# Cross-attention of two heads at once: two row tiles, two float32r parts, three rotating bank pairs

**Profiler page.** How to read it: one execution, slowest core, us unless ns; L and a number is a source line. 1 busy time by engine, 2 the same in 40 slices (tenths; PEclk the granted TensorE clock), 3 DMA queues, 4 the chain that set the end, 5 groups by cost and what they waited for, 6 DMA issues and landing times. The chain is left out here.

```text
span 1667.7 us, 36472 instructions
## 1 busy us (share of the span) xinstructions
PE 1530.9 (92%) x12088; PEld 938.3 (56%) x12088; DVE 1232.5 (74%) x2300; ACT 912.9 (55%) x1627; POOL 96.2 (6%) x62
## 2 busy tenths in 40 slices
PE   5988928999999999999999999978597999999999
PEld 4777703444444444444444444444375899999998
DVE  7999947888888888888888888745476655555554
ACT  2555606777777777777777777812272322222221
POOL 2222250000000000000000000002000000000000
PEclk9999958999999999999999999989698899999999
DMA  4999942222222222222222222112431111111100
GB/s 140 293 305 310 299 132 93 85 85 83 85 88 86 85 84 84 88 87 85 83 84 89 86 85 84 40 44 95 138 101 52 51 51 51 51 51 40 35 25 25
DMA packets 130295, 164.95 MB, mean 99 GB/s; under 512 B 12479, under 2 KB 104396, under 8 KB 124108
## 3 DMA queue, kind: packets, MB, share of 16 engines
q1 hardware_dynamic: 130252, 164.39, 32.2%
HBM read 111.34 MB, written 51.90 MB: 98 GB/s over the span
## 5 line engine op out<-in xcount | busy, mean ns | idle before, releaser
L676 DVE TENSOR_REDUCE mx<-psum 128x1 f32<-128x1024 f32 x512 | 623.6, 1222 | 122.4 <-PE psum L557 112.9
L643 ACT ACTIVATE probs<-psum 128x512 f32<-128x512 f32 x1024 | 609.5, 597 | 187.3 <-PE psum L574 142.8
L574 PE MATMUL psum<-q_st,k_st 100*128 100x256 bf16 x2048 | 397.0, 276 | 1.1 <-ACT q_st L658 0.3
L557 PE MATMUL psum<-k_st,q_st 96*128 96x512 bf16 x1024 | 312.4, 387 | 48.3 <-DMA q_st<-q_parts 40.6
L574 PEld LDWEIGHTS psum<-q_st,k_st 100*128 100x128 bf16 x2048 | 153.1, 100 | 331.7 <-issue 203.1
L590 PE MATMUL psum<-probs,v_st 128*17 128x256 f32 x4096 | 324.1, 385 | 0.6 <-ACT pv_sb L653 0.6
L1323 ACT ACTIVATE hid<-psum,b_cur 128x512 f32<-128x512 f32 x128 | 88.3, 690 | 251.9 <-PE psum L1291 235.0
L1303 PEld LDWEIGHTS psum<-w_parts,hid_parts 128*128 128x128 f32 x1536 | 185.4, 192 | 0.6
L1303 PE MATMUL psum<-w_parts,hid_parts 128*128 128x256 f32 x1536 | 185.6, 283 | 0.0
L1291 PE MATMUL psum<-x_parts,w_parts 128*128 128x512 f32 x768 | 180.8, 397 | 0.0
L1291 PEld LDWEIGHTS psum<-x_parts,w_parts 128*128 128x128 f32 x768 | 146.7, 192 | 31.0 <-issue 0.3
(11 more groups left out here) (166 smaller groups left out, 1617.7 us busy)
## 6 DMA issues: line engine op xcount, KB each, us to landing
k_parts<-kparts SPq DMA_DIRECT2D x64, 384.0 KB, 4.5
k_st<-k_parts SPq DMA_DIRECT2D x64, 384.0 KB
v_heads<-vals SPq DMA_DIRECT2D x16, 1088.0 KB, 8.0
v_st<-v_heads SPq DMA_DIRECT2D x64, 272.0 KB, 5.8
k_st<-k_parts SPq DMA_DIRECT2D x64, 256.0 KB
w<-in_e_w SPq DMA_DIRECT2D x16, 1024.0 KB, 5.1
ctx_a<-in_ctxT SPq DMA_DIRECT2D x32, 256.0 KB, 4.9
k_st<-k_parts SPq DMA_DIRECT2D x64, 128.0 KB
```

Of the source, the lines that this page charges most:

```text
L557: mm = pe.matmul(psum[:, M_BANK + 2 * (jj % 2) + k, :], q_st[b][0:PARTS, qc * P:qc * P + P], k_st[b][0:PARTS, (kb + k) * 512:(kb + k + 1) ...
L574: mm = pe.matmul(psum[:, S_BANK + j % 2, k * T:k * T + T], k_st[b][:, c * P:c * P + P], q_st[b][:, :], start=True, stop=True)
L643: act.activation(probs[:, r % 2, j * 512:j * 512 + 512], psum[:, S_BANK + j % 2, :], ACT.Exp).then_inc(s["exp"], 1)
L676: v.tensor_reduce(mx[:, r % 2, jj:jj + 1], psum[:, M_BANK + 2 * (jj % 2):M_BANK + 2 * (jj % 2) + 2, :], AX.XY, ALU.max).then_inc(s["m_read ...
```

**Timings so far.**

| quantity | value |
|---|---|
| median of three executions | 1669.43 us |
| span of the profiled execution | 1667.7 us |
| projections of the context (saturated stretch) | 50 to about 200 us |
| first product of cross-attention | 239.1 us |
| TensorE busy over the span | 1530.9 us (92%) |
| VectorE busy | 1232.5 us (74%) |
| ScalarE busy | 912.9 us (55%) |
| mean granted TensorE clock | 0.962 of 2.4 GHz |

**Computes.**

```
x = x + cross_attention(layernorm(x), ctx)      # the change
x = x + self_attention(layernorm(x))
x = x + experts(layernorm(x))
# cross_attention, per head (B*H = 64 heads, d = 16, 256 queries, 4096 keys):
s = clip(q @ k.T * d**-0.5, -10000, 10000)
p = softmax(s)
o = p @ v                                       # then o @ Wo + bo
```

**Patch.** Keys and queries are split into two float32r parts (high and the rest) instead of three bfloat16 ones, and three products are made instead of six: 3 x 16 rows and 2 for the maximum, 50 rows in all. Two heads stand one above the other, at partitions 0 and 64, and each has its own matmul in its own half of the rows, so a unit holds the work of what was a slot. A pair has 16 units, and 32 pairs are worked off. Maxima and transposed scores rotate through the same three pairs of banks; one exponential covers 128 x 1024; the probabilities have a ring of four units; the branch on the flag now encloses the VectorE work of a whole period.

```diff
+QROWS = 3 * DH + 2
...
-        k_parts = dram("k_parts", (3, NH, DH, S), BF16)
-        q_parts = dram("q_parts", (3, NH, DH, T), BF16)
+        k_parts = dram("k_parts", (2, NH, DH, S), F32)
+        q_parts = dram("q_parts", (NH, QROWS, T), F32)
...
+        sp.wait_ge(s_const, 2)
+        sp.dma_start(q_parts[:, 2 * DH:2 * DH + 2, :], zeros[:].bitcast(F32).rearrange("n (r t) -> n r t", r=2)).then_inc(s_store, 16)
...
+        for first, part in ((0, 0), (DH, 0), (2 * DH + 2, 1)):
...
-    def rest_and_low(v):
+    def low(v):
         for n in range(4):
             v.wait_ge(s_hi, n + 1)
-            v.tensor_tensor(rest[:, n, :], q_full[:, n, :], parts[:, 0, n, :], ALU.subtract).then_inc(s_rest, 1)
-        for n in range(4):
-            v.wait_ge(s_mid, n + 1)
-            v.tensor_tensor(parts[:, 2, n, :], rest[:, n, :], parts[:, 1, n, :], ALU.subtract).then_inc(s_low, 2)
+            v.tensor_tensor(parts[:, 1, n, :], q_full[:, n, :], parts[:, 0, n, :].bitcast(F32), ALU.subtract
+                            ).then_inc(s_low, 1)
 
     steps = dict(load=load, store=store, constants_and_norm=constants_and_norm, products=products,
...
-        parts = sb("kparts", [P, 2, 3, FC, KB], BF16)
-        rest = sb("krest", [P, 2, FC, KB], F32)
+        parts = sb("kparts", [P, 2, 2, FC, KB], F32R)
...
-                for c in range(FC):
-                    act.wait_ge(s_rest, 2 * n + c + 1)
-                    act.copy(parts[:, p, 1, c, :], rest[:, p, c, :]).then_inc(s_mid, 1)
...
+                wait(v, s_store[p], 32 * (2 * i + r // 2))
                 for c in range(FC):
                     v.wait_ge(s_hi, 2 * n + c + 1)
-                    wait(v, s_mid, 2 * (n - 2) + c + 1)
-                    wait(v, s_low, 2 * (n - 2) + c + 1)
-                    v.tensor_tensor(rest[:, p, c, :], psum[:, 2 * p + c, :], parts[:, p, 0, c, :],
-                                    ALU.subtract).then_inc(s_rest, 1)
-                for c in range(FC):
-                    v.wait_ge(s_mid, 2 * n + c + 1)
-                    v.tensor_tensor(parts[:, p, 2, c, :], rest[:, p, c, :], parts[:, p, 1, c, :],
+                    v.tensor_tensor(parts[:, p, 1, c, :], psum[:, 2 * p + c, :], parts[:, p, 0, c, :].bitcast(F32),
                                     ALU.subtract).then_inc(s_low, 1)
 
             lead(0, 0)
             queries["full"](v)
...
+    BUFS, UNITS, RING = 4, 16, 4
+    PAIRS_ALL = NH // 2
+    LAG_S, LAG_V = UNITS + 4, UNITS + 6
+    ROW = 2 * DH
...
+        k_st = [sb(f"k_st{n}", [P, S], F32R) for n in range(BUFS)]
+        q_st = [sb(f"q_st{n}", [P, T], F32R) for n in range(BUFS)]
+        v_st = [sb(f"v_st{n}", [P, 2, NC * VW], F32) for n in range(BUFS)]
+        probs = sb("probs", [P, RING, 2, 512], F32)
...
+        def of_scores(i, r, jj):
+            return (i, r - 1 - (jj < 4), (jj - 4) % UNITS)
+
+        def of_values(i, r, jj):
+            return (i, r - 1 - (jj < 6), (jj - 6) % UNITS)
+
+        def m_banks(jj):
+            return 2 * ((2 * jj) % 3)
+
+        def s_banks(jj):
+            return 2 * ((2 * jj + 1) % 3)
...
+            def load(i, b):
+                p = BUFS * i + b
+                wait(sp, s["s_ready"], UNITS * (p - BUFS + 1))
+                for h in range(2):
+                    at = 64 * h
+                    sp.dma_start(k_st[b][at:at + DH, :].bitcast(F32), k_parts[0, bass.ds(2 * p + h, 1)]).then_inc(s_kq[b], 16)
+                    sp.dma_start(k_st[b][at + DH:at + 2 * DH, :].bitcast(F32), k_parts[1, bass.ds(2 * p + h, 1)]).then_inc(s_kq[b], 16)
+                    sp.dma_start(k_st[b][at + ROW + 2:at + QROWS, :].bitcast(F32), k_parts[0, bass.ds(2 * p + h, 1)]).then_inc(s_kq[b], 16)
+                    sp.dma_start(q_st[b][at:at + QROWS, :].bitcast(F32), q_parts[bass.ds(2 * p + h, 1)]).then_inc(s_kq[b], 16)
+                wait(sp, s["pv"], UNITS * (p - BUFS + 1))
+                sp.dma_start(v_st[b][:], v_heads.rearrange("b h p c w -> p (b h) (c w)")[:, bass.ds(2 * p, 2)]
+                             ).then_inc(s_vl[b], 16)
...
+                for h in range(2):
+                    wait(g, s["ones"], 2 * (n - 1) + h)
+                    g.memset(k_st[n][64 * h + ROW:64 * h + ROW + 2, :].bitcast(F32), 1.0).then_inc(s["ones"], 1)
...
+                p, b = pair(i, r), r % BUFS
...
+                    pe.wait_ge(s_kq[b], 16 * KQ_DMAS * (i + r // BUFS + 1))
+                    pe.wait_ge(*((s["ones"], 2 * b) if b else (s["zero"], 3)))
+                    wait(pe, s["m_read"], UNITS * p)
+                elif isinstance(p, int) and UNITS * p + jj < LAG_V:
+                    wait(pe, s["m_read"], UNITS * p + jj - 2)
+                wait(pe, s["exp"], UNITS * p + jj - (LAG_V if jj == 1 else LAG_V - 1))
+                qc, kb = jj // 8, jj % 8
+                for h in range(2):
+                    rows = slice(64 * h, 64 * h + QROWS)
+                    mm = pe.matmul(psum[:, m_banks(jj) + h, :], q_st[b][rows, qc * P:qc * P + P],
+                                   k_st[b][rows, kb * 512:kb * 512 + 512], start=True, stop=True)
+                mm.then_inc(s["m_ready"], 1)
...
+            def scores(i, r, jj):
+                of = of_scores(i, r, jj)
+                p, b, u = pair(*of[:2]), of[1] % BUFS, of[2]
+                if p is None:
+                    return
+                if u == 0:
+                    pe.wait_ge(s["row"], 2 * (p + 1))
+                now = BUFS * i + r
+                last = isinstance(now, int) and now >= PAIRS_ALL
+                if jj == 0:
+                    pe.wait_ge(s["exp"], UNITS * p + u)
+                elif last and jj > 1:
+                    pe.wait_ge(s["exp"], UNITS * p + u - 2)
+                else:
+                    pe.wait_ge(s["m_read"], UNITS * PAIRS_ALL if last else UNITS * now + jj)
                 for k in range(2):
+                    for h in range(2):
+                        rows = slice(64 * h, 64 * h + QROWS)
+                        c = 2 * u + k
+                        mm = pe.matmul(psum[:, s_banks(jj) + h, k * T:k * T + T], k_st[b][rows, c * P:c * P + P],
+                                       q_st[b][rows, :], start=True, stop=True)
...
+                if u == 0:
+                    pe.wait_ge(s_vl[b], 16 * (of[0] + of[1] // BUFS + 1))
+                    wait(pe, s["o_read"], p - 1)
+                pe.wait_ge(s["clamp"], UNITS * p + u + 1)
+                pe.wait_ge(s["exp"], UNITS * p + u + 1)
+                for h in range(2):
+                    for k in range(2):
+                        c, at = 2 * u + k, 32 * (2 * h + k)
+                        mm = pe.matmul(psum[at:at + VW, PV_BANK + of[1] % 2, 0:T], v_st[b][:, h, c * VW:c * VW + VW],
+                                       probs[:, u % RING, h, k * T:k * T + T], start=(u == 0), stop=(u == UNITS - 1))
+                mm.then_inc(s["pv"], 1)
...
+                pe.wait_ge(s["low"], p + 1)
+                pe.wait_ge(s["inside"], p + 1)
+                wait(pe, s["o_read"], p - 1)
+                for qc in range(2):
+                    for h in range(2):
+                        pe.matmul(psum[32 * h:32 * h + 2, PV_BANK + r % 2, qc * P:qc * P + P],
+                                  m_parts[:, qc, h, :].bitcast(F32), ident[:], start=True, stop=True)
+                pe.matmul(psum[FLAG_ROW:FLAG_ROW + 1, PV_BANK + r % 2, FLAG_AT:FLAG_AT + 4], ones_col[:],
+                          inside[:].rearrange("p q h -> p (q h)"), start=True, stop=True).then_inc(s["turned"], 1)
...
+            def period(i, r):
+                for jj in range(UNITS):
+                    maxima(i, r, jj)
+                    if jj == 3:
+                        turn_maxima(i, r - 1)
+                    if jj == 7:
+                        output(i, r - 2)
+                    values(i, r, jj)
+                    scores(i, r, jj)
...
+                act.wait_ge(s["s_ready"], UNITS * p + u + 1)
+                wait(act, s["pv"], UNITS * p + u - RING + 1)
+                act.activation(probs[:, u % RING], psum[:, s_banks(jj):s_banks(jj) + 2, :], ACT.Exp).then_inc(s["exp"], 1)
...
+            for n in range(2):
+                v.memset(psum[:, PV_BANK + n, 0:T], 0.0)
+            v.wait_ge(s["ones"], 2 * (BUFS - 1))
...
+                v.wait_ge(s["m_ready"], UNITS * p + jj + 1)
+                v.tensor_reduce(mx[:, r % 2, jj, :], psum[:, m_banks(jj):m_banks(jj) + 2, :], AX.X,
+                                ALU.max).then_inc(s["m_read"], 1)
...
+            def maxima_of(i, r, clipped):
+
+                for jj in range(5, UNITS):
+                    row_max(i, r, jj)
+                    if clipped:
+                        clamp(i, r - 1, jj - 5)
+                    if jj == 9:
+                        finish(i, r - 2)
+                chain_first(i, r)
+                for jj in range(5):
+                    row_max(i, r + 1, jj)
+                    if clipped:
+                        clamp(i, r - 1, jj + UNITS - 5)
```

(186 more changed lines are left out.)

184 lines of the change are left out of this document (39 added, 145 removed).

**Forecast.** TensorE bounds cross-attention before the change and VectorE after it; 1669 - 112 (32 pairs) + 15 (projections) + 17 (filling, draining, first loads) = 1589 us, with a range of 1540 to 1665 us.

**Effect.** Change in run time: +1.2%.

The changed kernel took 1696.97 us in the median of four runs (1686.61 to 1708.34), the kernel before 1675.11 us (1668.35 to 1688.72). The ratio is 1.012, with a 95% interval of 1.008 to 1.017: 1.2% slower. The profiled execution took 1686.61 us, its span is 1684.8 us and its mean granted clock 0.905, against 0.962 before.

The account below looks back on a forecast made before the run.

Parts of the forecast that it names:

- 22.3 us instead of 25.8, so 32 pairs save 112 us: Cross-attention: a pair of heads would take 22.3 us instead of 25.8, saving 112 us over 32 pairs.
- VectorE setting the pace: Cross-attention: with TensorE's unit at 1.0 to 1.3 us, VectorE bounds: 1.30 us per unit plus 1.5 us per pair.
- The overlap of row tiles: Cross-attention: matmuls in upper and lower row halves overlap, halving maxima and scores; TensorE's unit falls to 1.0 to 1.3 us.
- What is given back: Projections cost 15 us more for larger key parts; filling, draining and loads and constants before the first unit 17 us.
- the longer runs: Projections: key parts grow from 25 to 34 MB, 27 us at the old rate; runs twice as long, estimated 15 us.
- The strongest way to the other side: Row tiles do not overlap or weight loads queue; TensorE keeps about 1.55 us per unit: about 1690 us; slower, chance 0.16.

**Why the prediction was wrong.**

**What decided the outcome.** The forecast was 1589 us; the changed kernel took 1697.0 us against 1675.1 us. The change saves per pair what it was forecast to save and loses nearly all of it where the loop over pairs jumps back, because the code of one iteration no longer stays loaded and is fetched again; with some 30 us given back elsewhere, the kernel is slower. A pair holds two heads' worth of instructions, and the loop still takes four periods per iteration, so an iteration is twice as long in code: 224 products of the three large lines per pair (7168 over 32 pairs) with as many weight loads make 1792 instructions of TensorE per iteration, where four heads made 896; VectorE's loop has grown from 168 instructions to 515, counted in the programs that the two kernels build, with both arms of every branch and the steps on registers. At each of six jumps TensorE stood 4.0 us and VectorE, a little later, 3.9 us, with a packet of code under way in every one of these stops. Behind each stop the granted clock fell from 1.00 to 0.50 (from 330 to 1000 us it is 0.90 in the mean), and at 0.50 the reductions came 2.14 us apart instead of some 1.3 us. The twelve periods touched lost 98.8 us against undisturbed ones. With the loop written out for both engines the kernel took 1603.8 us, 4% faster than before and 93 us faster than the change; the old kernel with its loop body doubled and nothing else changed took 1728.3 us instead of 1672.4 us, with the same stops.

The Trainium skill states the mechanism on the page "Runtime: NRT & Kernel Launch", section "Instruction fetch mechanics": each engine has a small instruction memory refilled in blocks and in order, and a taken branch to code that is no longer there waits for a fetch by DMA. The traces agree, with 4.0 us per jump on TensorE and 62 packets of code on its queue from 330 to 1000 us, where the kernel before had one. That page of the Trainium skill gives 2048 instructions for TensorE and 512 for most other engines. TensorE's 1792, to which waits and small products come, lie near that bound. VectorE stood 2.9 us per jump in the old kernel with its loop body doubled, whose loop has some 330 instructions on VectorE; that is below the bound, and there the measurement decides.

**The step that failed** is "22.3 us instead of 25.8, so 32 pairs save 112 us": the period of an undisturbed pair was multiplied by all pairs. The period itself was nearly right, 22.6 us measured against the 22.3 us forecast; but 12 of the periods were 25 to 36 us long. The sum had no term for the jumps of the loop, which cost VectorE 0.4 us each in the kernel before and TensorE nothing that its waits show; here they cost 98.8 us. The change kept four periods per iteration and doubled each, and the diff shows both.

That the period came out so close is in part luck. It was added up from VectorE setting the pace: 16 units of 1.30 us, and 1.5 us for flag, branch, chain and division. In two undisturbed periods of 45 us TensorE was busy for 43.42 us and VectorE for 39.70 us, and VectorE waited 3.6 us for TensorE's products, TensorE 0.8 us for VectorE: TensorE, at 1.23 us per unit, is still the fuller engine.

**The overlap of row tiles** was forecast to bring TensorE's unit from 1.61 us per slot to between 1.0 and 1.3 us; undisturbed it was 1.23 us, against 1.54 us in a slot before, so this step held. The maxima went from 0.44 to 0.33 us and the scores from 0.54 to 0.34 us, short of half. On its page "TensorEngine Tiling (Array Packing)", section "Theoretical Speedup", the Trainium skill gives two row tiles up to twice the speed. The factors here, 1.3 and 1.6, stay within that.

**What is given back** was sized well in sum. The forecast had 15 us for the projections and 17 us for filling, draining and the loads and constants ahead of the first unit, 32 us together. Measured, the first reduction of cross-attention came 17.4 us later and filling and draining took 12.9 us more, 30.3 us together; the two splits do not match part by part. DMA moved 340 instead of 311 GB/s in the projections, so they cost less than at the old rate, as assumed; that the longer runs did it is not shown. Without the jumps the sum nearly comes out: with the loop written out for both engines the kernel took 1603.8 us, against the 1589 us predicted and inside the range of 1540 to 1665 us.

**The strongest way to the other side** was named as row tiles that do not overlap, with 1690 us. The time is close to the measured 1697 us, but that is chance and not the cause: the tiles overlap, and the kernel with the same tiles and no jump is the fastest of all, 1603.8 us.

**What to carry to other kernels.**

When a change puts more work into a loop body, count its instructions per engine, both arms of a branch included, and look at the instruction queues in the profile: packets of code in a steady loop that had none mean that the jumps back fetch again. Write such a loop out for all engines that stop and not for one: with VectorE's loop alone written out this kernel was slower still, 1714.4 us, and with TensorE's alone it took 1655.3 us, where both together gave 1603.8 us. Fewer periods per iteration should do as well, but no run here tried it. And price a stop of TensorE by the periods that it touches, not by its length: six pairs of stops held TensorE for 24.1 + 20.3 us and cost 98.8 us, since the clock fell behind each.

**What the runs showed of the hardware that had not been expected.**

- Code fetched in a row costs nearly nothing. With both loops written out, TensorE's queue brought 57 packets of code in 670 us and TensorE's waits for "issue" were 2.3 us in all; with a jump in the loop, 62 packets went with stops of 4.0 us each.
- A loop of VectorE with some 330 instructions, the old kernel's with its body doubled, already stood 2.9 us at each jump back, while the old kernel's own loop of 168 cost 0.4 us.
- A fetch can also stop TensorE inside an iteration: with VectorE's loop written out and its own kept, it stood eight times for 3.2 us in the middle of the products of the values, with a packet of code under way on its queue in six of them and just arriving in the other two, in addition to the six stops at the jump.
- A stop of TensorE need not be long to be followed by half the clock: with both loops written out, standing for 1.13 us and for 0.90 us was followed by stretches with the clock at 0.66, and the two periods took 26.2 and 27.0 us instead of some 23 us.
